# A Swin block's MLP in row and column tiles of TensorE, with one norm for two halves

## What was changed

fc1 uses each half's weights once per image: the 64 channels of one image are the rows of a 64x128 tile, so two matmuls in different row groups take the place of one block-diagonal matmul. fc2 contracts over 128 hidden values of one image and writes 64 partitions, so two matmuls stand in different column groups. A Gelu covers two PSUM banks. The squares of two halves are averaged into 32 partitions for each half and image, so that one run of the eight VectorE operations serves a pair of halves, and a new matmul (`m_spread`) spreads the root over 64 partitions each. ScalarE copies the centred values to SBUF. The norms of the first two pairs are begun in the last two attention halves. The second buffer of the hidden values and the third one of the norm lie in the attention's `ptb`.

```diff
-        hid = [hidb[:, i] for i in range(4)]
+        hid = [hidb[:].rearrange("p (c r) n -> p c r n", c=2), ptb[:, 0].rearrange("p (c r) n -> p c r n", c=2)]
...
-                f1=sb(f"f1{k}", [128, 4, 128]), f2=sb(f"f2{k}", [128, 4, 128]),
+                f1=sb(f"f1{k}", [128, 2, 128]), f2=sb(f"f2{k}", [128, 2, CH]),
...
+        mzb = sb("mzb", [128, 2, TOK])
+        mz = [[z[0][:, :], z[1][:, :]], [mzb[:, 0], mzb[:, 1]], [ptb[:, 1, 0], ptb[:, 1, 1]]]
+        msqb = [sq, lv[1]]
...
-        mX, mV, mF1, mF2 = [PS[7], PS[3]], PS[6], PS[0:2], PS[2]
+        mF, mY, mV, mW = psum[:, 0:4], PS[4], PS[5], [PS[7], PS[6]]
...
+                    evac_v(G + 1, 1 - u, f)
                 if tail:
                     tail[0]()
-                if ahead > 0:
...
                 if g + 1 + AHEAD < HALVES:
                     x_high(base // HALVES, g + 1)
+                if tail and ahead > 0:
+                    tail[1]()
                 expo(G, 1, f)
-                if tail:
+                o_copy(G, 0, f)
+                if tail and ahead == 0:
                     tail[1]()
-                o_copy(G, 0, f)
...
+                pairs = PAIRS * blk
+                def m_copy(q):
+                    act.wait_ge(mxc, pairs + q + 1)
+                    if q == 0:
+                        act.wait_ge(z_done, base + HALVES)
+                    for c in range(2):
+                        nc.scalar.activation(mz[q % 3][c], mW[c][:, 0:TOK], ACT.Copy).then_inc(mcopy, 1)
+                def m_square(q):
+                    act.wait_ge(mcopy, 2 * (pairs + q) + 2)
+                    if pairs + q:
+                        act.wait_ge(mvar, pairs + q)
+                    for c in range(2):
+                        last = nc.scalar.activation(msqb[c][:, :], mz[q % 3][c], ACT.Square)
+                    last.then_inc(msq, 1)
+                def m_variance(q):
+                    act.wait_ge(mvar, pairs + q + 1)
+                    if q:
+                        act.wait_ge(mlink, NLINK * (pairs + q))
+                    nc.scalar.activation(lv[0][:, :], mV[:, 0:TOK], ACT.Identity, bias=epsc[:, 0:1]).then_inc(mvar_used, 1)
+                def gelus(e):
+                    g = base + e
+                    for c in range(2):
+                        act.wait_ge(fc1_ready, 2 * g + c + 1)
+                        if g > 1:
+                            act.wait_ge(fc2_ready, g - 1)
+                        nc.scalar.activation(hid[e % 2][:, c], mF[:, 2 * c:2 * c + 2, 0:TOK], ACT.Gelu,
                                              bias=p["vec"][:, FB + c:FB + c + 1]).then_inc(gelu_done, 1)
...
+                def stats_of(q, *parts):
+                    for part in parts:
+                        part(q)
+                for g in range(HALVES - 4, HALVES - 2):
                     step(p, base, g, g % 2, False, HALVES - 1 - g, pair=g // 2)
...
+                step(p, base, HALVES - 2, 0, False, 1, pair=PAIRS - 1,
+                     tail=[lambda: stats_of(0, m_copy, m_square), lambda: m_variance(0)])
+                step(p, base, HALVES - 1, 1, False, 0,
+                     tail=[lambda: stats_of(1, m_copy, m_square), lambda: m_variance(1)])
                 o_copy(base + HALVES - 1, 1)
...
                 nxt = base + HALVES
...
+                for q in range(PAIRS):
+                    if q + 2 < PAIRS:
+                        m_copy(q + 2)
+                    if blk == 0 and q == PAIRS - 1:
+                        act.wait_ge(mvar, PAIRS)
+                        square(nxt)
+                    gelus(2 * q)
+                    if q + 2 < PAIRS:
+                        m_square(q + 2)
+                    if blk == 0 and q == PAIRS - 1:
+                        act.wait_ge(mz_done, nxt)
                         variance(nxt, 0, True)
...
+                    gelus(2 * q + 1)
+                    if q + 2 < PAIRS:
+                        m_variance(q + 2)
...
-                    nc.vector.tensor_copy(p["f2"][r, :, r], raw[r, 8 * CH:12 * CH].rearrange("p (k j) -> p k j", k=4))
+                nc.vector.tensor_scalar(p["f1"][:, :, :].rearrange("p c j -> p (c j)"), raw[:, 4 * CH:8 * CH],
+                                        v[:, G2:G2 + 1], None, ALU.mult)
+                for a in range(2):
+                    r = slice(CH * a, CH * a + CH)
+                    nc.vector.tensor_copy(p["f2"][r, :, :],
+                                          raw[r, 8 * CH:12 * CH].rearrange("p (c a j) -> p a c j", a=2, j=CH)[:, a])
...
-            def norm(g, buf, xps, used, link, done, zfree, after={}):
+            def root(g, v, used, link, after={}):
                 dve.wait_ge(used, g + 1)
-                if not (g == 0):
-                    dve.wait_ge(done, g)
                 n = [0]
-                v = lv[buf]
                 def ln(ins):
                     n[0] += 1
...
                 ln(nc.vector.scalar_tensor_tensor(lt[:, :], lt[:, :], -0.5 * THIRD ** 3, v[:, :], ALU.mult, ALU.mult))
                 ln(nc.vector.scalar_tensor_tensor(ly[:, :], lt[:, :], 1.5 * THIRD, ly[:, :], ALU.add, ALU.mult))
                 assert n[0] == NLINK
-                zfree()
-                nc.vector.tensor_tensor(z[buf][:, :], xps[:, 0:TOK], ly[:, :], ALU.mult).then_inc(done, 1)
             def anorm(g, buf, after={}, first=False):
-                norm(g, buf, bX, var_used, ln_link, z_done,
-                     lambda: None if first else dve.wait_ge(v_ready, g - 1), after)
+                if g:
+                    dve.wait_ge(z_done, g)
+                root(g, lv[buf], var_used, ln_link, after)
+                if not first:
+                    dve.wait_ge(v_ready, g - 1)
+                nc.vector.tensor_tensor(z[buf][:, :], bX[:, 0:TOK], ly[:, :], ALU.mult).then_inc(z_done, 1)
...
+                def m_root(q, after={}):
+                    if pairs + q:
+                        dve.wait_ge(mspread, pairs + q)
+                    root(pairs + q, lv[0], mvar_used, mlink, after)
+                def m_norm(q):
+                    dve.wait_ge(mspread, pairs + q + 1)
+                    for c in range(2):
+                        nc.vector.tensor_tensor(mz[q % 3][c], mz[q % 3][c], mW[c][:, 0:TOK], ALU.mult).then_inc(mz_done, 1)
...
-                    nc.vector.scalar_tensor_tensor(xcols(blk, g), mF2[:, 0:TOK], p["vec"][:, F2B:F2B + 1],
+                    nc.vector.scalar_tensor_tensor(xcols(blk, g), mY[:, 0:TOK], p["vec"][:, F2B:F2B + 1],
...
+                step(p, blk, base, HALVES - 2, 0, 1, lambda: m_root(0, {4: lambda: spread_max(base + HALVES - 1)}))
+                step(p, blk, base, HALVES - 1, 1, 0, lambda: m_norm(0))
+                G = base + HALVES - 1
+                recip(G, 0)
+                m_root(1, {4: lambda: recip(G, 1)})
                 if blk == 0:
                     nc.vector.memset(lt[:, 0:1], 0.0).then_inc(s_btab, 1)
...
+                residual(p, blk, base, HALVES - 2, mY)
                 if blk:
...
                     nc.vector.tensor_reduce(wcol[:, SUM0:SUM0 + 1], XW[1][:, 0:TOK], AX.X, ALU.add).then_inc(w_dve, 1)
...
                     dve.wait_ge(w_pe, PSTEP["shift"])
...
+                    nc.vector.scalar_tensor_tensor(wcol[:, SHIFTC:SHIFTC + 1], mV[:, 0:1], 1.0 / (2 * TOK),
                                                    p["vec"][:, F2B:F2B + 1], ALU.mult, ALU.add).then_inc(w_dve, 1)
...
+                nxt = base + HALVES
+                for q in range(PAIRS):
+                    if q + 1 < PAIRS:
+                        m_norm(q + 1)
+                    if q + 2 < PAIRS:
+                        m_root(q + 2, {2: lambda: mresidual(2 * q)})
+                    elif q + 1 < PAIRS or blk:
+                        mresidual(2 * q)
+                    else:
+                        dve.wait_ge(fc1_ready, 2 * nxt - 4)
+                        dve.wait_ge(mspread, PAIRS)
+                        anorm(nxt, 0, {4: lambda: mresidual(2 * q)})
+                    mresidual(2 * q + 1)
+                    if q == 0:
+                        residual(p, blk, base, HALVES - 1, mY)
...
+                if tail:
+                    tail[0]()
                 if g > 1:
-                    pe.wait_ge(v_done, 2 * G + 4 if ahead > 0 else 2 * G + 2)
+                    if ahead > 0:
+                        pe.wait_ge(v_done, 2 * G + 4)
                     proj(p, G - 2)
                 if ahead > 0:
                     scores(p, blk, nb, G + 1, 1, lambda i: (max_done, 4 * G + 5 + i))
-                if tail:
-                    tail[0]()
                 if ahead > 2:
                     if first:
                         pe.wait_ge(var_used, G + 3)
                     f_var(G + 3)
+                if tail:
+                    tail[1]()
                 if ahead > 1:
                     if g > 1:
                         pe.wait_ge(res_done, G - 1)
...
                 scores_t(p, blk, u, G, 1, u, pair,
```

(223 more changed lines are left out.)

38 lines of the change are left out of this document (5 added, 33 removed).

## The computation

```python
def layer_norm(x, g, b):
    mu = jnp.mean(x, axis=-1, keepdims=True)
    var = jnp.var(x, axis=-1, keepdims=True)
    return (x - mu) * jax.lax.rsqrt(var + EPS) * g + b

def swin_block_fn(x, shift, mask, ...):
    ...                                                 # x = x + window attention of layer_norm(x)
    z = layer_norm(x, ln2_g, ln2_b)
    z = jax.nn.gelu(z @ fc1_w + fc1_b, approximate=False)   # fc1_w: (64, 256)
    return x + (z @ fc2_w + fc2_b)                          # fc2_w: (256, 64)

x = swin_block_fn(x, 0, MASK0, ...)
x = swin_block_fn(x, 3, MASK1, ...)
...                                                     # then a whitening in groups of 16 channels
```

## Where the time went without the edit

| | before |
|---|---|
| time, median of 3 runs | 905.83 us (905.62 to 911.31) |
| profiled execution: its time, its span | 913.9 us, 912.1 us |
| mean granted TensorE clock | 0.941 |
| PE busy, weight loads | 820.0 us (90%), 565.1 us (62%) |
| DVE, ACT, POOL busy | 588.5 us (65%), 378.6 us (42%), 218.2 us (24%) |

### Its profile

How to read it: one execution, slowest core, us unless ns; L and a number is a source line. 1 busy time by engine, 2 the same in 40 slices (tenths; PEclk the granted TensorE clock), 3 DMA queues, 4 the chain that set the end, 5 groups by cost and what they waited for, 6 DMA issues and landing times.

```text
span 912.1 us, 35605 instructions
## 1 busy us (share of the span) xinstructions
PE 820.0 (90%) x15686; PEld 565.1 (62%) x15686; DVE 588.5 (65%) x1047; ACT 378.6 (42%) x676; POOL 218.2 (24%) x507
## 2 busy tenths in 40 slices
PE   3777899998999889999859999999999989999968
PEld 2645677676776655555436676776667645555648
DVE  2636887676778448888655666767666378887033
ACT  1513445354443344455423444544444345454400
POOL 4000122122120103435400211212211026565100
PEclk9768999999999889999977999999999989999959
DMA  9100121121111110000001111112112110000004
GB/s 225 19 29 24 46 62 56 44 63 57 51 63 48 59 33 10 1 1 0 19 19 32 59 51 52 60 50 66 50 45 68 34 40 0 1 1 0 2 0 142
DMA packets 47662, 38.34 MB, mean 42 GB/s; under 512 B 28564, under 2 KB 46996, under 8 KB 47508
## 3 DMA queue, kind: packets, MB, share of 16 engines
q1 hardware_dynamic: 46496, 33.96, 12.8%
q10 hardware_dynamic: 1012, 2.10, 0.7%
HBM read 18.37 MB, written 4.01 MB: 25 GB/s over the span
## 4 chain that ended last, share of the span: by engine, by line
PE 44%; DVE 3%; issue 2%; DMA 1%; ACT 0%; SPq 0%; POOL 0%; DVEq 0%; ACTq 0%
PE psum L1008 43%; DVE nmax L799 1%; PE psum L1370 1%; DMA dens<-rpk 1%; DMA rec<-dens 0%; DVE kexp L980 0%; ACT lv L477 0%; DVE kexp L982 0%; DVE lt L779 0%; DVE ly L786 0%; DVE lt L780 0%; DVE lt L785 0%; POOL att L409 0%; DVE ly L777 0%; DVE z L789 0%
## 5 line engine op out<-in xcount | busy, mean ns | idle before, releaser
L409 POOL TENSOR_TENSOR att<-osb,rec 128x392 f32<-128x392 f32 x64 | 72.0, 1125 | 425.0 <-DMA rec<-dens 406.0
L799 DVE TENSOR_REDUCE nmax<-psum 113x16 f32<-113x784 f32 x128 | 118.5, 968 | 71.7 <-PE psum L1008 71.7
L518 ACT ACTIVATE pt<-psum 113x784 f32<-113x784 f32 x128 | 98.6, 822 | 122.2 <-PE psum L1008 122.2
L610 ACT ACTIVATE hid<-psum,vecb 128x392 f32<-128x392 f32 x128 | 75.1, 587 | 96.9 <-PE psum L1008 92.4
L1008 PE MATMUL psum<-bt,dup_r 113*113 113x392 f32 x256 | 102.6, 401 | 2.3 <-DVE nmax L799 2.1
L1008 PE MATMUL psum<-z,f 128*128 128x392 f32 x256 | 97.5, 504 | 0.1
L1008 PE MATMUL psum<-hid,f 128*128 128x392 f32 x256 | 89.9, 493 | 0.0
L1008 PE MATMUL psum<-rx,sel_r 128*113 128x392 f32 x256 | 88.6, 346 | 0.0
L1008 PE MATMUL psum<-kexp,qsb 32*49 32x98 f32 x4096 | 73.7, 262 | 10.4 <-issue 9.8
L825 DVE RECIPROCAL rpk<-dpk 64x49 f32<-64x49 f32 x64 | 28.9, 452 | 76.1 <-DMA dpk<-osb 76.0
L1008 PEld LDWEIGHTS psum<-kexp,qsb 32*49 32x49 f32 x4096 | 57.0, 123 | 30.2 <-issue 29.2
(11 more groups left out here) (154 smaller groups left out, 1321.7 us busy)
## 6 DMA issues: line engine op xcount, KB each, us to landing
rec<-dens SPq DMA_DIRECT2D x64, 196.0 KB
kexp<-ksb SPq DMA_DIRECT2D x128, 49.0 KB
qexp<-qsb SPq DMA_DIRECT2D x128, 49.0 KB
XW<-x_dram SPq DMA_DIRECT2D x14, 196.0 KB, 4.7
out_dram<-XW SPq DMA_DIRECT2D x14, 196.0 KB, 2.4
dpk<-osb SPq DMA_DIRECT2D x64, 12.2 KB
dens<-rpk SPq DMA_DIRECT2D x64, 12.2 KB, 2.6
pt<-w_dram ACTq DMA_DIRECT2D x2, 384.0 KB, 7.4
```

The costliest lines, as they stand in the source:

```text
L409: nc.gpsimd.tensor_tensor(att[:, 4 * part:4 * part + 4, :], osb[part][:, :].rearrange("p (a n) -> p a n", a=4), rec[part][:, :].rearrange( ...
L518: nc.scalar.activation(pt[grp][:, b:b + 2, :], SC[0:KROWS, b:b + 2, 0:BANK], ACT.Exp)\
L610: nc.scalar.activation(hid[c], mF1[c % 2][:, 0:TOK], ACT.Gelu, bias=p["vec"][:, FB + c:FB + c + 1]).then_inc(gelu_done, 1)
L799: nc.vector.tensor_reduce(nmax[:, GWIN * grp:GWIN * grp + GWIN, :].rearrange("p w (g a) -> p a w g", g=2)[:, b:b + 2], SC[0:KROWS, b:b + 2 ...
```

## Forecast, written ahead of the run

The prediction took TensorE to bound the kernel in both MLPs, with the ScalarE and VectorE chain nearly tying after the change. Its sum was 905.8 - 72 (16 pairs, 4.5 us less each) + 1, about 835 us, range 816 to 858 us.

## Timing with the edit

Faster: a run takes 8.1% less time than it did.

The changed kernel takes 833.18 us (median of 4 runs, 832.29 to 836.73) where the kernel before takes 905.73 us in the same comparison: a ratio of 0.9194, 95% interval 0.9148 to 0.9239. A second comparison, on another chip, gave 836.88 against 913.37 us, a ratio of 0.9158 (0.9088 to 0.9228).

A forecast was written before the change was run, and what follows sets the result against it.

The forecast's parts named there:

- TensorE bounds the MLP, with 6.58 us for a half: Both MLPs before the change: TensorE busy throughout at full clock, one half taking 6.58 us.
- The tiles overlap as the attention's do, and a pair of halves costs TensorE 8.2 us: MLP matmuls: tiles in different rows or columns overlap fully, so a pair costs TensorE 8.2 us instead of 13.2.
- The loop of TensorE and the chain over ScalarE and VectorE nearly tie, so 8.7 us for a pair: MLP pair: TensorE 8.2 us, dependent chain 8 us, VectorE work 7.2 us; taken as 8.7 us, 4.5 us less.
- the forecast 72: Both MLPs: 4.5 us less for each pair of halves, 72 us saved over 16 pairs.
- The moves of GpSimd still fit: Second MLP: GpSimd, busy 12.61 of 20 us before the change, still fits in the shorter loop.
- The early norms and the later projections cancel to 1 us lost: MLP ends: early norms shorten each beginning, last projections wait for a shared bank and residuals; net 1 us lost.
- 835 us: Whole kernel: 905.8 - 72 + 1, about 835 us, range 816 to 858 us; faster by over 1% 0.95.
- The other side, tiles that do not overlap at this size: MLP matmuls: 64-row and 64-column fp32 tiles do not overlap, 17 us in all, kernel near 970 us; slower 0.03.

## Review

### Why the prediction came out

The main cause: fc1 and fc2 of 64 rows or 64 columns run two at a time on TensorE, which bounds the MLP before and after. With everything of the change kept but fc1 and fc2 padded back to 128 rows and columns, the kernel took 911.3 us beside 912.1 us for the kernel before: without that overlap nothing is left of the gain. The overlap needs the norm for two halves beside it, whose worth shows in the third point.

- **TensorE bounds the MLP, with 6.58 us for a half.** Right. In the steady part it was busy without a gap at the full clock before, and is so after.
- **The tiles overlap as the attention's do, and a pair of halves costs TensorE 8.2 us.** Right: 8.10 us instead of 13.16. Padded, fc1 of a half takes 2.73 us from start to start; in row tiles 1.42 to 1.51, about 1.86 times faster. The 8.2 us were reached partly by luck, since the sum took durations with the pipelined end of the last matmul in them. From start to start before, fc1, fc2 and a norm matmul took 2.63, 2.63 and 0.66 us in each half; full overlap would be 2.63 + 2.63 + 3 x 0.66 = 7.24 us, and 0.86 us in a pair are lost at the borders of the groups, which the sum left out. The Trainium skill, "TensorEngine Tiling (Array Packing)", section "Tiling Modes", says that changing the tiling mode drains TensorE. The trace agrees weakly: of the seven borders in a pair, the five where the tile's shape changes cost 0.1 to 0.2 us each, the two where it stays 0.05 and 0.1 us; no run here separates a drain from the uneven end of a group.
- **The loop of TensorE and the chain over ScalarE and VectorE nearly tie, so 8.7 us for a pair.** The tie was right, the extra 0.5 us above TensorE's 8.2 was the mis-sized term. VectorE was busy 6.54 us in a pair, not 7.2, and from the spread to the root's end the chain takes 7.46 us, not 8. The root ends 0.64 us before TensorE is ready for it, so the loop of TensorE alone sets the pair, and 16 x 5.06 = 81 us are saved in the steady part instead of the forecast 72. How near the tie is shows when the root is done twice: the pair takes 13.60 us, TensorE waits 3.6 us in it, and the kernel takes 922.8 us. The tiles alone, with VectorE's old amount of work, 10.6 us in a pair, would not have brought this gain; the norm for two halves makes room for it and gives nothing by itself.
- **The moves of GpSimd still fit.** Right: its last one ends 3.0 us behind the last residual of the second MLP in both kernels.
- **The early norms and the later projections cancel to 1 us lost.** Right in sum: by the traces 80.0 us are gained where the steady pairs save 81; the MLPs came out 82.7 us shorter, and the stages behind them some 3 us longer. What each of the two is worth was not forecast. The early norms are worth 20 to 23 us by the medians: begun only behind the attention, the first fc1 waits for their whole chain, 15.8 us in the profiled execution, of which some 3.8 us are the price of the clock at 0.50. They do not lengthen the attention, which takes 258.9 us before and 258.8 us after.
- **835 us.** The median is 833.18 us, 72.6 us less than before. That it came out within 2 us is partly luck: the saving in the MLPs was forecast some 10 us too small, and the medians differ by less than the traces do. The traces differ by 80.0 us, but the profiled execution of the kernel before took 913.9 us, 8.2 us above the median, while that of the changed one was near its median. In a second comparison the medians differ by 76.5 us. The MLPs repeat to 1 us in two profiles of each kernel, so the rest would lie in other stages of the kernel before in its shorter executions; no trace of such a one shows it.
- **The other side, tiles that do not overlap at this size,** did not come: 128x64 and 64x128 fp32 tiles with 392 columns overlap almost in full.

### What to carry to other kernels

Block-diagonal weights on an engine that is busy without a gap are wasted time: half of each matmul is zeros, and here row tiles for a short contraction and column tiles for a narrow output gave nearly a factor of two. Before counting on it, add up the next loop, here the dependent chain over ScalarE and VectorE: it was 0.64 us shorter than the new TensorE loop, and only because one root served two halves. Begin the new pipeline's first chain while the old one still runs: here a late start cost the chain itself, some 10 us, and on top of it some 4 us for the lower clock behind the waits.

### What the runs showed of the hardware

- With the root done twice TensorE waited 3.6 to 3.8 us in a steady pair, and the granted clock fell from 2.4 to 1.2 GHz for matmuls behind the wait, pair after pair: in the first MLP the spread took 1.48 us to the next start instead of 0.75. In the changed kernel from 360 to 380 us, where TensorE does not wait, the clock stays at 1.00.
- Four 64x64 tiles that write two PSUM banks, each bank from both row groups but in different partitions, took 0.82 us for the four products of a pair, where one 128x128 product of one half took 0.66.
